# One-hots of an expert routing in bfloat16 with eight columns innermost, and later places for a store's wait and for the gates

### Which function is being tuned?

```python
t = _to_tokens(x)                                  # 4096 tokens x 256
gate_logits = _ln_t(t) @ gate_w.T                  # 8 experts
topk_vals, topk_idx = jax.lax.top_k(gate_logits, 2)
topk_w = jax.nn.softmax(topk_vals, axis=-1)
for e in range(8):
    h = gelu(x_flat @ w1[e].T + b1[e])             # 256 -> 1024
    y = h @ w2[e].T + b2[e]                        # 1024 -> 256
    out = out + comb[:, e:e + 1] * y
t = t + out
```

### What was edited?

The wait for all stores leaves the end of the front; GpSimd waits for them ahead of its first gather, VectorE ahead of its first weight copy. The buffers of weights and gathered rows are declared earlier, and so lie elsewhere. The low and high parts of the slots, the token numbers and a copy of the row of indices (`IOTA8`, each index eight times) are now bfloat16, and the one-hots are laid out with the eight columns of a group innermost: VectorE writes runs of eight, TensorE reads one column of every eight. The product with the token numbers is two instructions instead of one. The gates (`P21`) and the experts of the units (`TEC` to `TE`) are computed behind the table, and the gates are turned after all eight groups and copied behind the first weight copy. ScalarE loads its GELU table ahead of its wait for the routing.

```diff
 PAIRS = 32
 UNITS = PAIRS + NT - 2 * PAIRS
 OUT_ROWS = TOK + 2 * P
-R_DIF, R_CHOSEN, R_ALL = 14, 15, 56
+R_DIF, R_CHOSEN, R_ALL = 14, 15, 58
 
 
 def on_pool(i):
 ...
             store_x3(B - 1)
             store_tm(B - 1)
             sp.wait_ge(experts_loaded, 2 * E * 16)
-            sp.wait_ge(stored, B * 32)
             sp.wait_ge(next_loaded, (B + 1) * 16)
             sp.wait_ge(c_loaded, 16 * len(ROUTING_CONSTANTS))
 
 ...
         restart = sb("restart", [P, E, NG_])
         W1, W2 = expert_weights(experts)
         EQ, CAND, OH1, OH2, LG2, POS = (sb(n, [P, NG_, E]) for n in ("eq", "cand", "oh1", "oh2", "lg2", "pos"))
+
+        W1S = sb("w1s", [P, 2, CT, HID])
+        XG = sb("XG", [P, 4, C])
         TOT, INCL = (sb(n, [P, E, NG_]) for n in ("tot", "incl"))
         M1, M2, IDX, DIF, EX, SLF = (sb(n, [P, NG_]) for n in ("m1", "m2", "idx", "dif", "ex", "slf"))
         P21 = sb("p21", [P, 2, NG_])
         P21T = sb("p21t", [2 * NG_, P])
         SLOT = sb("slot", [P, 2, NG_], U32)
         LO_I, HI_I = (sb(n, [P, 2, NG_], U32) for n in ("lo_i", "hi_i"))
-        LO, HI = (sb(n, [P, 2, NG_]) for n in ("lo", "hi"))
+        LO, HI = (sb(n, [P, 2, NG_], BF16) for n in ("lo", "hi"))
+        TOKB = sb("tokb", [P, 2, 2, NG_], BF16)
         PADI, PAIRI = (sb(n, [P, E], U32) for n in ("padi", "pairi"))
         PADF, PAIRF, ODDF, PINC, OINC, OSTART, SHIFT, DELTA = (
             sb(n, [P, E]) for n in ("padf", "pairf", "oddf", "pinc", "oinc", "ostart", "shift", "delta"))
 ...
         HGT = sb("hgt", [P, 2, HB, 2 * P])
 
         onehots = HGT[:, 0, :, :].rearrange("p k m -> p (k m)").bitcast(BF16)
-        OLO = onehots[:, 0:16 * P].rearrange("p (g k m) -> p g k m", g=2, k=8)
-        TILE1 = onehots[:, 16 * P:16 * (P + NT)].rearrange("p (g k t) -> p g k t", g=2, k=8)
-        OHI = HGT[:, 1, :, :].rearrange("p k m -> p (k m)").bitcast(BF16)[:, 0:32 * NT].rearrange(
-            "p (g k i t) -> p g k i t", g=2, k=8, i=2)
-        W1S = sb("w1s", [P, 2, CT, HID])
-        XG = sb("XG", [P, 4, C])
+        OLO = onehots[:, 0:16 * P].rearrange("p (g m k) -> p g m k", g=2, k=8)
+        TILE1 = onehots[:, 16 * P:16 * (P + NT)].rearrange("p (g t k) -> p g t k", g=2, k=8)
+        upper = HGT[:, 1, :, :].rearrange("p k m -> p (k m)").bitcast(BF16)
+        OHI = upper[:, 0:32 * NT].rearrange("p (g n k) -> p g n k", g=2, k=8)
+        IOTA8 = upper[:, 32 * NT:32 * NT + 8 * P].rearrange("p (m k) -> p m k", k=8)
         XGT = sb("XGT", [P, 2, CT, 2 * P])
         YS = sb("YS", [P, 4, C])
 
 ...
                 pool.indirect_dma_start(out, bass.IndirectOffsetOnAxis(ap=SCAT[:, tile:tile + 1], axis=0),
                                         YS[:, tile % 4, :], None, compute_op=ALU.add).then_inc(added, 16)
 
+            pool.wait_ge(stored, B * 32)
             pool.wait_ge(tab_done, 1)
             for tile in range(4):
                 gather(tile)
 ...
             for g in range(8):
                 pe.wait_ge(onehot_ready, 2 * g + 2)
                 for k in range(8):
-                    i = mm(psum[:, 2, 0:2 * NT], OLO[:, g % 2, k, :],
-                           OHI[:, g % 2, k, :, :].rearrange("p i t -> p (i t)"), g == 0 and k == 0,
+                    i = mm(psum[:, 2, 0:2 * NT], OLO[:, g % 2, :, k], OHI[:, g % 2, :, k], g == 0 and k == 0,
                            g == 7 and k == 7)
                 i.then_inc(onehot_used, 1)
-                if g == 0:
-                    pe.wait_ge(route, R_ALL)
-                    pe.wait_ge(c_loaded, C_ALL)
-                    nc.tensor.transpose(psum[0:2 * NG_, 3, 0:P], P21[:, :, :].rearrange("p j n -> p (j n)"),
-                                        ident[:, :]).then_inc(gates_turned, 1)
+            pe.wait_ge(route, R_ALL)
+            pe.wait_ge(c_loaded, C_ALL)
+            nc.tensor.transpose(psum[0:2 * NG_, 3, 0:P], P21[:, :, :].rearrange("p j n -> p (j n)"),
+                                ident[:, :]).then_inc(gates_turned, 1)
 
             def turn_rows(u, k, ready):
                 for j in range(width(u)):
 ...
                                q == 0, q == HB - 1)
                     m.then_inc(m2_ready, 1)
 
-            pe.wait_ge(route, R_ALL)
-            pe.wait_ge(c_loaded, C_ALL)
             turn_rows(0, 0, 16)
             turn_rows(1, 1, 16)
             up(0, 0)
 ...
         def _(act):
             act.wait_ge(route, R_DIF)
             nc.scalar.activation(EX[:, :], DIF[:, :], ACT.Exp).then_inc(route_exp, 1)
+            nc.scalar.preload_act_table_set(GELU)
             act.wait_ge(route, R_ALL)
             act.wait_ge(c_loaded, C_ALL)
 
 ...
             step(v.tensor_tensor(LG2[:, :, :], OH1[:, :, :], OH2[:, :, :], ALU.add))
             assert done[0] == R_CHOSEN
 
+            step(v.tensor_copy(IOTA8[:, :, :], iota_p[:, :].unsqueeze(2).broadcast_to((P, P, 8))))
+            step(v.tensor_copy(TOKB[:, :, :, :].rearrange("p i j n -> p j n i"), token[:, :, :, :]))
             dve.wait_ge(rank_ready, 1)
             step(v.tensor_copy(TOT[:, :, :].rearrange("p e n -> p n e"),
                                psum[:, 1, 0:NG_ * E].rearrange("p (n e) -> p n e", n=NG_)))
 ...
             step(v.tensor_scalar(HI_I[:, :, :], SLOT[:, :, :], 7, None, ALU.logical_shift_right))
             step(v.tensor_copy(LO[:, :, :], LO_I[:, :, :]))
             step(v.tensor_copy(HI[:, :, :], HI_I[:, :, :]))
-            dve.wait_ge(route_exp, 1)
-            step(v.tensor_scalar(P21[:, 0, :], EX[:, :], 1.0, None, ALU.add))
-            step(v.reciprocal(P21[:, 1, :], P21[:, 0, :]))
-            step(v.tensor_tensor(P21[:, 0, :], EX[:, :], P21[:, 1, :], ALU.mult))
-            early = done[0]
-            assert early == R_ALL - 4
             lo, hi = (x[:, :, :].rearrange("p j n -> p (j n)") for x in (LO, HI))
-            tok = token[:, :, :, :].rearrange("p j n i -> p (j n) i")
+            tok = TOKB[:, :, :, :].rearrange("p i j n -> p i (j n)")
             for g in range(8):
                 s = slice(8 * g, 8 * g + 8)
                 if g >= 2:
                     dve.wait_ge(onehot_used, g - 1)
-                v.tensor_tensor(OLO[:, g % 2, :, :], iota_p[:, :].unsqueeze(1).broadcast_to((P, 8, P)),
-                                lo[:, s].unsqueeze(2).broadcast_to((P, 8, P)), ALU.is_equal).then_inc(onehot_ready, 1)
-                v.tensor_tensor(TILE1[:, g % 2, :, :], iota_p[:, 0:NT].unsqueeze(1).broadcast_to((P, 8, NT)),
-                                hi[:, s].unsqueeze(2).broadcast_to((P, 8, NT)), ALU.is_equal).then_inc(onehot_tile, 1)
+                v.tensor_tensor(TILE1[:, g % 2, :, :], IOTA8[:, 0:NT, :], hi[:, s].unsqueeze(1).broadcast_to((P, NT, 8)),
+                                ALU.is_equal).then_inc(onehot_tile, 1)
+                v.tensor_tensor(OLO[:, g % 2, :, :], IOTA8[:, :, :], lo[:, s].unsqueeze(1).broadcast_to((P, P, 8)),
+                                ALU.is_equal).then_inc(onehot_ready, 1)
                 dve.wait_ge(onehot_tile, g + 1)
-                v.tensor_tensor(OHI[:, g % 2, :, :, :], TILE1[:, g % 2, :, :].unsqueeze(2).broadcast_to((P, 8, 2, NT)),
-                                tok[:, s, :].unsqueeze(3).broadcast_to((P, 8, 2, NT)), ALU.mult).then_inc(onehot_ready, 1)
-                if g == 0:
-
-                    step(v.tensor_tensor(TEC[:, :, :], STARTS[:, :, :].rearrange("p a e -> p (a e)").unsqueeze(1).broadcast_to(
-                        (P, UNITS, 2 * E)), iota_u[:, :].unsqueeze(2).broadcast_to((P, UNITS, 2 * E)), ALU.is_le))
-                    step(v.tensor_reduce(TEF[:, :], TEC[:, :, :], AX_X, ALU.add))
-                    step(v.tensor_scalar(TEI[:, :], TEF[:, :], -1.0, None, ALU.add))
-                    step(v.tensor_scalar(TE[:, :].bitcast(U32), TEI[:, :], E - 1, None, ALU.bitwise_and))
-                    assert done[0] == R_ALL
-            dve.wait_ge(gates_turned, 1)
-            v.tensor_copy(P21T[:, :], psum[0:2 * NG_, 3, 0:P]).then_inc(gates_copied, 1)
+                for i in range(2):
+                    m = v.tensor_tensor(OHI[:, g % 2, i * NT:(i + 1) * NT, :], TILE1[:, g % 2, :, :],
+                                        tok[:, i, s].unsqueeze(1).broadcast_to((P, NT, 8)), ALU.mult)
+                m.then_inc(onehot_ready, 1)
             dve.wait_ge(onehot_used, 8)
             table = [0]
 
 ...
             table_step(v.tensor_copy(ROWF[:, :], TAB[:, :]))
             v.tensor_tensor(SCAT[:, :], ROWF[:, :], EMPTY[:, :], ALU.add).then_inc(tab_done, 1)
 
+            step(v.tensor_tensor(TEC[:, :, :], STARTS[:, :, :].rearrange("p a e -> p (a e)").unsqueeze(1).broadcast_to(
+                (P, UNITS, 2 * E)), iota_u[:, :].unsqueeze(2).broadcast_to((P, UNITS, 2 * E)), ALU.is_le))
+            step(v.tensor_reduce(TEF[:, :], TEC[:, :, :], AX_X, ALU.add))
+            step(v.tensor_scalar(TEI[:, :], TEF[:, :], -1.0, None, ALU.add))
+            step(v.tensor_scalar(TE[:, :].bitcast(U32), TEI[:, :], E - 1, None, ALU.bitwise_and))
+            dve.wait_ge(route_exp, 1)
```

(20 more changed lines are left out.)

### What does the profiler show before the change?

The page is one execution under the profiler, slowest core; times in us unless marked ns, Lnnn a source line. Parts: engine busy times, 40 slices in busy tenths (PEclk is TensorE's granted clock), DMA queues, the critical chain, the costliest instruction groups (busy, mean ns, idle before and its releaser), DMA issues. The chain is left out here.

```text
span 1844.4 us, 22487 instructions
## 1 busy us (share of the span) xinstructions
PE 1562.0 (85%) x6433; PEld 996.5 (54%) x6434; DVE 1182.3 (64%) x1368; ACT 946.9 (51%) x1758; POOL 1074.2 (58%) x574
## 2 busy tenths in 40 slices
PE   5588898988789888888898888773499999999997
PEld 2233335643335553333564333453388888888896
DVE  3399998489998579999658989846622222222222
ACT  6857665876664876775677666431022222222222
POOL 0499991279994159999037999400345555545543
PEclk9899999999999999999998999996699999999999
DMA  3256560156662057564025656552022222222221
GB/s 103 95 204 211 208 214 1 49 190 234 221 214 73 1 168 250 189 213 159 2 74 192 234 194 228 207 215 71 21 34 38 34 38 36 40 34 37 37 31 28
DMA packets 78400, 222.41 MB, mean 121 GB/s; under 512 B 12588, under 2 KB 31349, under 8 KB 74966
## 3 DMA queue, kind: packets, MB, share of 16 engines
q1 hardware_dynamic: 62390, 202.54, 31.6%
q0 software_dynamic: 15904, 18.66, 6.3%
HBM read 199.76 MB, written 19.82 MB: 119 GB/s over the span
## 5 line engine op out<-in xcount | busy, mean ns | idle before, releaser
L462 PE MATMUL psum<-HC_sb,ident_sb 128*128 128x512 f32 x768 | 371.4, 609 | 39.0 <-DVE HC_sb L1561 24.8
L462 PE MATMUL psum<-experts_sb 64*128 64x512 f32 (+5 forms) x882 | 275.3, 548 | 78.6 <-DVE HC_sb L1561 24.3
L1968 ACT ACTIVATE hgt_sb<-psum_moe,b_sb 128x256 f32<-128x256 f32 (+1 forms) x312 | 116.2, 455 | 380.8 <-PE psum_moe L1875 380.8
L1127 ACT ACTIVATE psum<-experts_sb 128x1024 f32<-128x1024 f32 x192 | 212.7, 1111 | 168.3 <-DVE experts_sb L1551 106.9
L1551 DVE TENSOR_TENSOR_SCAN experts_sb<-psum,DBX_sb 128x1024 f32<-128x1024 f32 x108 | 244.2, 2276 | 23.6 <-ACT psum L1127 17.2
L2120 DVE TENSOR_TENSOR YS_sb<-psum_moe,b_sb 128x256 f32<-128x256 f32 x71 | 30.2, 425 | 356.2 <-PE psum_moe L1875 356.2
L1875 PE MATMUL psum_moe<-XGT_sb,w1s_sb 128*128 128x256 f32 (+1 forms) x1248 | 254.1, 362 | 0.0
L1875 PE MATMUL psum_moe<-experts_sb,hgt_sb 128*128 x1136 | 251.7, 379 | 0.7 <-DVE YS_sb L2120 0.7
L1852 POOL DMA_INDIRECT out<-YS_sb,scat_sb x71 | 129.1, 1818 | 207.2 <-DVE YS_sb L2124 192.1
L462 PEld LDWEIGHTS psum<-HC_sb,ident_sb 128*128 128x128 f32 x768 | 139.4, 192 | 199.8 <-issue 101.7
L1875 PEld LDWEIGHTS psum_moe<-XGT_sb,w1s_sb 128*128 128x128 f32 x1248 | 219.0, 191 | 25.3
(11 more groups left out here) (298 smaller groups left out, 2379.4 us busy)
## 6 DMA issues: line engine op xcount, KB each, us to landing
DA_sb<-bc_rows SPq DMA_DIRECT2D x96, 512.0 KB, 4.8
X_XT_sb<-bc_rows SPq DMA_DIRECT2D x92, 512.0 KB, 4.1
experts_sb<-bc_rows SPq DMA_DIRECT2D x48, 512.0 KB, 5.1
SQ_sb<-bc_rows SPq DMA_DIRECT2D x48, 512.0 KB, 5.4
T_sb<-bc_rows SPq DMA_DIRECT2D x20, 512.0 KB, 5.8
experts_sb<-w1T SPq DMA_DIRECT2D x8, 1024.0 KB, 18.5
experts_sb<-w2T SPq DMA_DIRECT2D x8, 1024.0 KB, 20.4
X_sb<-x_tok SPq DMA_DIRECT2D x5, 1024.0 KB, 6.9
```

The source lines that it names most:

```text
L462: return nc.tensor.matmul(o, lhsT, rhs, start=start, stop=stop, **k)
L1127: nc.scalar.activation(DECAY_SB if is_turned(i) else decays[i % 2], DT[:, c, :], ACT.Exp, scale=a_neg[:, s:s + 1]).then_inc(da_ready, 1)
L1968: m = nc.scalar.activation(HGT[:, k, 4 * h + q, 0:w], psum[:, 2 * h + q // 2, (q % 2) * 2 * P:(q % 2) * 2 * P + w], ACT.Gelu, bias=b1[:, b ...
```

### What were the times without the change?

| | |
|---|---|
| time, median of 3 | 1844.05 us (1843.04 to 1844.74) |
| profiled execution | 1846.15 us, its span 1844.4 us |
| TensorE busy | 1562.0 us (85%) |
| VectorE busy | 1182.3 us (64%) |
| end of the front to the first expert matmul | 1260.9 to 1324.1 us of the span |

### What was expected?

VectorE's lone chain from the last batch to the first expert matmul, with TensorE idle, was taken as the bound. 4.0 + 2.95 + 11 - 2.1 = 15.9 us saved gave 1828 us; predicted 1828.5, range 1826 to 1838.

### Did it help?

New time over old: 0.9955, so close to no change.

The changed kernel takes 1836.1 us (median of 5 runs, 1831.4 to 1837.05) against 1844.05: a ratio of 0.9955, 95% interval 0.9942 to 0.9967, so 8.3 us less, between 6.1 and 10.7. The profiled execution took 1831.4 us, the shortest of the five; that of before took 1846.15.

A forecast was written before the change was run, and what follows sets the result against it.

The forecast's parts named there:

- the store's wait: End of the front: SyncE waited 4.0 us for the last store, which routing does not need; 4.0 us go.
- the faster one-hots: VectorE's one-hots before the table: a group falls from 3.17 to 1.8 us, eight save 11 us; bounds 11 saved, 1.5 lost.
- the late gates: Behind the table: gates stored an estimated 2.1 us later, delaying gate gathers and the unit-two gathers behind them; 2.1 us given back.
- TensorE keeps below VectorE's pace: Routing one-hot groups: TensorE's 1.12 us a group stays under VectorE's 1.8 us, so it does not limit the saving.
- a doubling of TensorE's group: Routing, TensorE reading every eighth column: milder rival, 2.3 us a group, kernel 1833 us; no chance of its own given.
- The gates and unit experts behind the table: VectorE's chain before the table: moving these steps out takes about 2.95 us off it; 2.1 us given back later.

### Why the prediction held, and which of its steps failed

I forecast 1828.5 us in a range of 1826 to 1838; measured were 1836.1. The direction was right, and so were the mechanisms of the store's wait, of the faster one-hots and of the late gates. One step was wrong, that TensorE keeps below VectorE's pace, and each of the three gains came out smaller than its term: 8.3 us (6.1 to 10.7) were gained where 15.9 had been summed. The range held because it reached far above the sum; no miss made up for another.

**The main cause is the bfloat16 one-hots.** With the new one-hots alone, the wait for the stores and the gates in their old places, the kernel took 1836.38 us against 1845.69 (ratio 0.9948, interval 0.9931 to 0.9965), and the stretch from the first routing step to the table fell from 49.59 to 41.15 us: 8.4 us, where 11 were forecast. The whole change, at 0.9955 (0.9942 to 0.9967), gains no more than that in measured time; over the passage from the last store's issue to the third unit it gains 2.0 us more (79.34 to 77.32). VectorE's operation on 1,024 elements went from 1.22 to 0.69 us, and its work on a group from 3.17 to 1.79 us, the 1.8 of the forecast, which had taken the rate from a copy of floats. The number type and the order of the columns changed together; no run separates the two. The Trainium skill, VectorE: DVE Perf Modes, section The perf-mode tier table, says that a two-tensor operation on bfloat16 runs at twice the rate of one on floats; the trace agrees in the main, at 0.69 against 1.22 us.

**The step that failed is that TensorE stays under VectorE's pace.** I had said that TensorE's 1.12 us a group would fit beneath VectorE's 1.8. But with eight columns innermost TensorE reads every eighth column, and a group then takes it 1.72 us of weight loads and 2.29 us from the first load to VectorE's step behind the last group. There are two buffers, and one is refilled only when its group is multiplied, so two groups take one filling, one multiplying and the waits between: in the trace two fillings of one buffer start 4.15 us apart, 2.07 us a group. With TensorE made to read adjacent columns, as many of them, the loads took 0.84 us, the pitch (the time from one group to the next) was VectorE's own 1.69 us, the time behind the last group's first load 1.16 us, and the stretch to the table 34.84 us against 38.53. So the stride took back 3.7 us. The forecast named a doubling of TensorE's group, at 1833 us, as a milder rival; the group did about double, from 1.12 to 2.29 us, though the pitch came to 2.07 us and not to the 2.3 of that rival. The Trainium skill, Advanced Engine Details and Errata, section SBUF Cachelines, says that reads which each touch another 16-byte line are slower; eight bfloat16 columns are 16 bytes, and the trace agrees in direction, 2.29 against 1.16 us.

**The moved wait for the stores** was forecast at 4.0 us. The routing did start 3.9 us sooner after the last store's issue (5.07 to 1.14 us). But wherever GpSimd waits for the stores ahead of the table, its first gather starts 0.95 us behind the table (0.3 where it does not), and the way from the table to the first expert matmul takes 9.3 to 9.7 us instead of 8.5 or 8.6. Moved alone, the wait brought a ratio of 0.9976 (interval 0.9966 to 0.9985; 1839.82 against 1844.82 us) and 3.0 us over the passage.

**The gates and unit experts behind the table** were forecast to leave 2.95 us of the chain and to give back 2.1. They left 2.6 us (41.15 to 38.53 us to the table) and gave back 3.3 (24.73 to 28.04 us from the first unit to the third): a loss of 0.7 us by the traces. With them put back, the kernel took 1834.11 us against 1844.82, ratio 0.9941 (0.9928 to 0.9955), which is not clear of the whole change's 0.9955. The mechanism was the forecast one: the gates' store is issued late, the gate gathers wait 2.86 us for it, the gathers of the third unit's rows stand behind them, and TensorE's wait ahead of the turn of those rows grows from 1.34 to 3.35 us, close to the 2.1 forecast. What I had not priced is the clock: TensorE's next matmuls, the second unit's, fell back to the lower clock and took 8.76 us instead of 7.07. With the rows of tiles 4 to 7 gathered ahead of the gates that wait was gone, and the kernel took 1831.54 us against 1844.82 (ratio 0.9921, 0.9902 to 0.9939). But in its profiled execution the stretch from the first unit to the third fell only to 26.19 us, because the clock rose later in the first unit and TensorE stood 1.78 us for a late GELU; the cause of that lateness is open.

The sum by the traces: 3.9 us from the stores and 11.1 on the way to the table, less 1.1 from there to the first expert matmul, 3.3 from the first unit to the third and 0.4 behind, leaves 10.3 us; the measured 8.3 has that within its interval. The front's end, which differs by up to 10 us between the profiled executions, is too unsteady to read more from their whole times.

### What carries over to other kernels?

A layout that doubles one engine's rate can slow the engine that reads it: price the reader's stride as well. Where two buffers tie both engines, price the full round of filling, multiplying and waiting too: here half of it, 2.07 us, was longer than VectorE's own pitch (1.69 us) and than TensorE's weight loads (1.72 us) for a group. A step moved off the chain is not free if a queue behind it serves in order: here the late gate store held up row gathers that needed no gate. Where a program's front varies by more than the gain, compare the stretch that the change touches, from one event to another, and let the medians confirm it.

### What did the hardware show that I had not expected?

TensorE's granted clock was 0.50 (1.2 GHz) through the whole routing, before and after, and reached 1.00 (2.4 GHz) within the first expert unit. Whether it kept that level went with the time that TensorE stood idle between the first unit and the second. The changed kernel by stretches (stretch, its length, busy us of PE, PEld, DVE, ACT and POOL with counts, granted clock, DMA share, GB/s):

```profile
1305.30:1313.60 8.30, 8.30 (x34) 6.82 (x32) 0.69 (x1) 1.57 (x4) 6.41 (x7) 0.85 0.06 11
1313.60:1316.90 3.30, 0.03 (x1) 0.00 (x0) 0.00 (x0) 1.57 (x4) 2.38 (x4) 1.00 0.20 60
1316.90:1319.00 2.10, 2.02 (x9) 1.75 (x10) 1.28 (x2) 0.00 (x0) 1.80 (x2) 0.77 0.21 63
1319.00:1321.00 2.00, 2.00 (x6) 1.63 (x5) 0.63 (x1) 0.00 (x0) 1.70 (x2) 0.50 0.01 0
1321.00:1323.00 2.00, 2.00 (x9) 1.73 (x9) 0.00 (x0) 0.11 (x1) 0.01 (x1) 0.89 0.21 66
1323.00:1326.20 3.20, 3.20 (x16) 2.81 (x16) 0.00 (x0) 1.46 (x4) 0.00 (x0) 1.00 0.00 0
```

The clock fell to 0.50 after TensorE had stood 3.3 us, while it was already at work again, and took the second unit from 7.07 to 8.76 us. With adjacent columns read it had stood 3.5 us, and the unit took 8.76 us as well. In the kernel before, with the wait moved alone, with the one-hots alone and with the gates back, it stood 1.34, 0.52, 1.11 and 1.78 us; the clock stayed at 1.00, and the unit took 7.07 us.

A wait that is long satisfied was not free either: in the changed kernel GpSimd's first gather started 0.95 us behind the table, and with the one-hots alone, where GpSimd does not wait for the stores, 0.29 us. In a kernel that differs from the latter in the store's wait alone it was 0.95 us again. The runs do not show what GpSimd does in that time.
